# Softmax contexts of a causal attention: two full quads of key blocks per group in the third and fourth query chunk

## The chip, the cores and the metric

One core of a Trainium2 chip runs the whole program in one launch. The metric is the device time of an execution in microseconds (us); lower is better. The kernel before has a median of 1731.21 us over three runs (1731.05 to 1731.81).

## The reference, cut to what matters

The program is two layers of a small network on one sequence of 2048 tokens with 128 features: a state-space mixer, a first attention with a mixture of experts, a second attention, and a second mixture of experts. The change touches both attentions, which share one piece of code. Each has 16 heads of 8 features, is causal, and computes

```python
scores = jnp.einsum('bhqd,bhkd->bhqk', q, k)
scores = jnp.where(causal, scores, neg)
attn = jax.nn.softmax(scores, axis=-1)
ctx = jnp.einsum('bhqk,bhkd->bhqd', attn, v)
```

over 2048 queries and 2048 keys per head (the second attention writes the same with other names and scales after the mask). "Context" below is `ctx`: the probabilities times the values, with a column of ones beside the values that yields the sums of the softmax.

## The kernel before, in words

**Stages.** TensorE, VectorE, ScalarE, GpSimd and SyncE each run one instruction stream: mixer, attention 0, experts 0, attention 1, experts 1. They meet at semaphores. An attention has a prologue (projections, first row maxima) and then 16 heads. Two heads form a pair; the code of a pair is written out for the kinds "first", "mid" and "last" (`ORDERS`, lines 676 to 678), and "mid" is a loop of six pairs (line 1204). In a pair, b is 0 for the first head and 1 for the second.

**Work of a head.** The 2048 queries are cut into four chunks of 512 (c = 0 to 3), the keys into blocks of 128; four key blocks are a quad. Scores are stored keys by queries. For chunk c there is one diagonal quad (masked, with the parts left of the diagonal left out) and c full quads, so a head has four diagonal and six full quads. `SCORES` (lines 599 to 605) lists 36 score pieces, numbered 0 to 35: per chunk three for the diagonal quad and four for each full quad. In that order the full quads are f0 (pieces 6 to 9), f1 (13 to 16), f2 (17 to 20), f3 (24 to 27), f4 (28 to 31) and f5 (32 to 35).

- TensorE makes a score piece in one of three PSUM banks (`scores`, lines 1125 to 1133: L1129 is the product, L1132 adds the mask). Piece p+3 reuses the bank of piece p, so L1127 waits until ScalarE has read piece p.
- ScalarE takes the exponential of each piece into SBUF (`exp_piece`, L1301), in order. A full quad's probabilities go to one of four buffers (`NF`), a diagonal one's to one of two; line 1299 waits until the context that read the buffer last is done.
- TensorE multiplies the probabilities with the values (`context`, lines 1135 to 1152, L1148): four key blocks, each on its own group of 32 columns of the array and its own 32 partitions of one PSUM bank, in f32; one such f32 product appears in the trace as two matmuls, so a full quad is eight. All quads of a chunk are summed in that bank.
- When the last group of a chunk is done, ScalarE copies the bank out (`read_context`, L1292); the next chunk's diagonal group waits for that (L1140).
- In the same streams the row maxima of the next heads are found: TensorE makes 34 "max" pieces per head (`ring_piece`, L1117) into a ring of four PSUM banks, VectorE reduces each (`max_read`, L1389 for masked parts, L1392 for others). A piece waits until VectorE has read the one four before it (`ring_wait`). After the last of them, number 33, VectorE reduces and splits the result in five chained steps (`ring_read`, L1443 to L1447); TensorE then transposes it (the "maxrow" piece: L1120 waits for the split, L1121 is the transpose). VectorE copies it out (L1449), SyncE stores it to DRAM and loads it as rows of the next head's operands (lines 948 to 952).
- Once per pair TensorE also adds the four context groups of the pair before ("sum", L1158) and transposes them ("turn", L1165), and VectorE divides (L1454 to L1466). GpSimd copies values of the next head (L985) and adds two heads' contexts (L1000).

**Who sets the order.** `step_order` (lines 639 to 669) writes TensorE's order out for every head: for t = 0 to 35 it emits score piece t+3, then as many max pieces as the vector time planned up to t asks for, then the context group whose `SET_SLOT` is t. `SETS` (lines 610 to 612) is the list of groups: one quad each, ten per head. `SET_END` is the last score piece of a group, and `SET_SLOT` equals it. In a head of a mid pair the order from piece 16 on is, with S a score piece, m a max piece, a plus a piece of the next head, and C the contexts (for b = 0 a "turn" stands between m32 and S18):

```
S16 m31 S17 m32 S18 m33 S19 C(f1) S20 S21 m0 S22 m1 S23 maxrow m2 C(f2) S24 m3 S25 m4 S26 C(diagonal 3)
S27 m5 S28 m6 S29 m7 S30 m8 C(f3) S31 m9 m10 S32 S33 m11 S34 m12 C(f4) S35 m13 S0+ m14 S1+ m15 S2+ m16 C(f5)
```

The first head has no turn. In the last pair the maxima of b = 0 are made within 21 steps and m33 stands after S21, and b = 1 has score pieces and contexts only. The semaphore `context_done` counts groups; `sets_done`, `SET_OF` and `CHUNK_SET` turn a quad or a chunk into that count for ScalarE, SyncE and GpSimd.

Of the kernel before, what the change touches and what calls it, by code (L numbers as in the profile page):

```python
# [37 lines left out]
def program(nc, a, out):  # L38

    with ExitStack() as ctx:  # L40
# [568 lines left out]

        SETS = []  # L610
        for c in range(NC):
            SETS += [(c, [("diagonal", c)])] + [(c, [("full", c * (c - 1) // 2 + f)]) for f in range(c)]
        NS_H = len(SETS)
        SET_OF = {q: n for n, (_, quads) in enumerate(SETS) for q in quads}
        SET_END = [max(p for p, x in enumerate(SCORES) if x[2:] in quads) for _, quads in SETS]
# [1492 lines left out]
```

How the kernel before makes its waits and increments, by code:

```python
        def dve_link(e, ins):  # L116
            counts["dve"] += 1
            ins.then_inc(dve_step, 1)
            e.wait_ge(dve_step, counts["dve"])
# [1 line left out]
        def act_link(e, ins):  # L121
            counts["act"] += 1
            ins.then_inc(act_step, 1)
            e.wait_ge(act_step, counts["act"])
# [1 line left out]
        def pool_link(e, ins):  # L126
            counts["pool"] += 1
            ins.then_inc(pool_step, 1)
            e.wait_ge(pool_step, counts["pool"])
# [97 lines left out]
        def constants_pool(e):  # L227
            e.memset(ident[:, :], 0.0).then_inc(consts_zeroed, 1)
            e.wait_ge(consts_zeroed, 1)
            e.affine_select(out=ident[:, :], in_=ident[:, :], compare_op=ALU.not_equal, fill=1.0, base=0,
                            pattern=[[-1, P]], channel_multiplier=1).then_inc(consts_ready, 1)
            e.memset(xm[:, :, 0:3], 0.0).then_inc(consts_ready, 1)
            for m, v in ((ident_bf[:, :], 0.0), (mask_q[:, :], 0.0), (tri_bf[:, :], 1.0), (mask_k[:, :], 0.0), (select[:, :, :], 0.0),
                         (sum_groups[:, :], 0.0), (ones_bf[:, :], 1.0)):
                e.memset(m, v).then_inc(consts_zeroed, 1)
            e.wait_ge(consts_zeroed, 8)
            e.affine_select(out=ident_bf[:, :], in_=ident_bf[:, :], compare_op=ALU.not_equal, fill=1.0, base=0,
                            pattern=[[-1, P]], channel_multiplier=1).then_inc(consts_ready, 1)
            e.affine_select(out=mask_q[:, 2 * CW - P:], in_=mask_q[:, 2 * CW - P:], compare_op=ALU.is_ge, fill=NEG, base=0,
```

## Time and profile before

| what | value |
|---|---|
| median of three runs | 1731.21 us (1731.05 to 1731.81) |
| the profiled execution's own time | 1732.06 us |
| its span, first to last instruction | 1730.3 us |
| mean granted TensorE clock over the span | 0.911 of full speed |
| TensorE matmul busy | 1489.2 us, 86% |
| VectorE busy | 1262.9 us, 73% |
| ScalarE busy | 939.7 us, 54% |
| GpSimd busy | 441.4 us, 26% |
| DMA | 88.42 MB, mean 51 GB/s |

The profiled execution took 1.76 us more than its span, and 0.85 us more than the median of the runs. Shares of the span are averages over five stages with different limits; the two attentions, from about 418 to 845 us and from about 1077 to 1504 us, are half of it. In the trace a matmul's duration includes its way through the array, so matmuls overlap; the distance from one start to the next start is what a matmul holds the engine for.

### The profile page before, as it was taken

The page shows a single profiled execution, that of the slowest core. Times are in us where ns is not written, and L with a number is a line of the kernel's source. Part 1 is how long each engine was busy: PE and PEld are TensorE (multiplying, and loading weights), DVE is VectorE, ACT ScalarE, POOL GpSimd, SP SyncE. Part 2 cuts the span into 40 slices and gives each one's busy share as a digit, 9 for nine tenths or more (in the row PEclk, how much of TensorE's full clock was granted, in tenths as well). Part 3 has the DMA queues.
Part 4 walks back from the last instruction along what each step waited for, and adds up shares of the span by engine and source line. Part 5 has one row for each costly group of instructions (what it writes and reads, how often), then busy time and mean ns, then how long its engine had stood idle before and what let it go on. Part 6 is the DMA issues. An engine that isn't in the chain of part 4 may idle for free.

```text
span 1730.3 us, 29298 instructions
## 1 busy us (share of the span) xinstructions
PE 1489.2 (86%) x8522; PEld 691.0 (40%) x8522; DVE 1262.9 (73%) x2865; ACT 939.7 (54%) x1851; POOL 441.4 (26%) x304
## 2 busy tenths in 40 slices
PE   5767566679999999999738568999999999889998
PEld 2222222342343333433337532333434333356665
DVE  8699999658888888886282167888888888044444
ACT  4743333234777777777613242777777777641121
POOL 6479989311110011000125350000110001100000
PEclk9878899975999999999858865999999999879999
DMA  3112222023112112110074243121121111000001
GB/s 79 40 53 81 74 72 75 0 78 76 44 43 55 42 41 54 38 48 16 32 214 61 53 102 83 30 57 43 41 55 38 47 42 28 1 19 19 18 18 34
DMA packets 64436, 88.42 MB, mean 51 GB/s; under 512 B 13656, under 2 KB 47648, under 8 KB 64224
## 3 DMA queue, kind: packets, MB, share of 16 engines
q1 hardware_dynamic: 62320, 83.37, 17.0%
q0 software_dynamic: 2048, 4.20, 1.8%
q8 instruction: 35, 0.57, 0.1%
q14 instruction: 33, 0.27, 0.1%
HBM read 74.36 MB, written 13.17 MB: 51 GB/s over the span
## 4 chain that ended last, share of the span: by engine, by line
PE 69%; DVE 19%; ACT 6%; POOL 2%; issue 2%; DMA 1%; DVEq 0%; SPq 0%; POOLq 0%; ACTq 0%
PE psum_a L1148 16%; PE psum_a L1129 15%; PE psum_b L1117 13%; DVE arena L589 6%; DVE arena L556 4%; PE psum_b L1904 3%; PE psum_a L1904 3%; PE psum_a L309 2%; PE psum_b L1913 2%; ACT psum_a L480 2%; PE psum_a L1913 2%; POOL arena L1656 2%; PE psum_a L1132 2%; DVE extra L1392 1%; ACT arena L1301 1%
## 5 line engine op out<-in xcount | busy, mean ns | idle before, releaser
L1301 ACT ACTIVATE arena<-psum_a 128x512 f32<-128x512 f32 (+3 forms) x1280 | 594.1, 539 | 136.7 <-PE psum_a L1129 72.1
L1392 DVE TENSOR_REDUCE extra<-psum_b 128x1 f32<-128x512 f32 x768 | 488.2, 684 | 59.3 <-PE psum_b L1117 50.9
L1129 PE MATMUL psum_a<-arena 75*128 75x512 bf16 (+3 forms) x1280 | 417.1, 353 | 3.2 <-ACT arena L1301 1.8
L1117 PE MATMUL psum_b<-arena 72*128 72x512 bf16 (+2 forms) x1234 | 399.9, 362 | 3.3 <-DVE extra L1392 2.3
L1148 PE MATMUL psum_a<-arena,extra 128*32 128x512 f32 (+5 forms) x2944 | 312.5, 508 | 1.8 <-ACT arena L1301 1.4
L1389 DVE CUSTOM_DVE_ANT_0 extra<-psum_b,mask_q 128x128 bf16<-128x128 f32 (+3 forms) x512 | 225.1, 487 | 41.5 <-PE psum_b L1117 28.3
L1129 PEld LDWEIGHTS psum_a<-arena 75*128 75x128 bf16 x1280 | 119.1, 98 | 280.6 <-ACT arena L1301 206.7
L1000 POOL TENSOR_TENSOR arena<-arena 128x512 f32<-128x512 f32 x64 | 81.5, 1273 | 399.0 <-ACT arena L1292 268.1
L294 POOL TENSOR_TENSOR arena<-arena,extra 128x1024 f32<-128x1024 f32 x48 | 170.8, 3570 | 41.1 <-DVE arena L589 28.9
L1117 PEld LDWEIGHTS psum_b<-arena 72*128 72x128 bf16 x1234 | 114.3, 99 | 104.8 <-DVE extra L1392 13.6
L1148 PEld LDWEIGHTS psum_a<-arena,extra 128*32 128x32 f32 x2944 | 82.2, 108 | 119.6 <-ACT arena L1301 51.2
L1292 ACT ACTIVATE arena<-psum_a 128x512 f32<-128x512 f32 x128 | 76.4, 597 | 93.8 <-PE psum_a L1148 93.8
L394 PE MATMUL psum_b<-arena,ident 128*128 128x512 f32 x192 | 103.9, 682 | 16.3 <-DVE arena L566 10.9
L985 POOL COPY extra<-arena 128x128 f32 (+1 forms) x32 | 9.6, 302 | 406.7 <-PE psum_a L1148 406.7
L1132 PE MATMUL psum_a<-mask_k,ident_bf 128*128 128x128 bf16 x512 | 100.7, 222 | 0.0
L480 ACT ACTIVATE psum_a<-arena,a_neg 128x1024 f32<-128x1024 f32 x32 | 35.8, 1118 | 108.4 <-DVE arena L589 108.4
L384 PE MATMUL psum_a<-arena,select 96*128 96x512 bf16 x64 | 21.0, 412 | 66.2 <-DVE arena L556 64.9
L556 DVE TENSOR_TENSOR arena<-arena,psum_a 128x2048 f32<-128x2048 f32 x32 | 72.4, 2263 | 1.6 <-PE psum_a L384 1.6
L394 PEld LDWEIGHTS psum_b<-arena,ident 128*128 128x128 f32 x192 | 41.6, 221 | 65.1 <-issue 48.1
L1904 PE MATMUL psum_a<-arena 128*128 128x512 f32 x144 | 66.4, 605 | 0.0
L1904 PE MATMUL psum_b<-arena 128*128 128x512 f32 x144 | 64.8, 592 | 0.0
L1132 PEld LDWEIGHTS psum_a<-mask_k,ident_bf 128*128 128x128 bf16 x512 | 51.0, 100 | 32.0 <-issue 1.6
(321 smaller groups left out, 1743.6 us busy)
## 6 DMA issues: line engine op xcount, KB each, us to landing
arena<-q_parts SPq DMA_DIRECT2D x186, 96.0 KB
arena<-k_parts SPq DMA_DIRECT2D x186, 96.0 KB
extra<-c_rows SPq DMA_DIRECT2D x32, 512.0 KB, 3.5
arena<-in_L_ffn_fc_w_dram SPq DMA_DIRECT2D x32, 256.0 KB, 4.9
k_parts<-arena SPq DMA_DIRECT2D x40, 128.0 KB, 2.4
q_parts<-arena SPq DMA_DIRECT2D x24, 128.0 KB, 2.4
arena<-in_L_ffn_w_dram SPq DMA_DIRECT2D x24, 128.0 KB, 2.1
expert_outputs<-arena SPq DMA_DIRECT2D x16, 128.0 KB, 1.8
```

Of the source, the lines that this page charges most:

```text
L294: e.tensor_tensor(hc[step % 2][m], hs[step % 2][:, m, :], c_rows[step % NCB], ALU.mult).then_inc((hc0_done, hc1_done)[m], 1)
L394: i = e.matmul(psum_b[:, m * HALF + c * CW:m * HALF + (c + 1) * CW], ident[:, :], hc[step % 2][m][:, c * CW:(c + 1) * CW], start=(step % N ...
L556: e.tensor_tensor(dBu[step % 2], du[:, :, h * HALF:(h + 1) * HALF], psum_a[:, 0:HALF].unsqueeze(1).to_broadcast([P, NM, HALF]), ALU.mult). ...
L589: e.tensor_tensor_scan(hs[step % 2][:, m, :], (dA0, dA1[step % 2])[m], dBu[step % 2][:, m, :], start, ALU.mult, ALU.add).then_inc(scan_don ...
L1117: m = e.matmul(ps[:, at:at + width], s.mq[0:ROWS, b, i * P:(i + 1) * P], s.mk[0:ROWS, b, c * CW:c * CW + width], start=True, stop=True)
L1129: m = e.matmul(score_bank(p)[:, at:at + width], s.ek[0:ROWS + 3, b, j * P:(j + 1) * P], s.eq[0:ROWS + 3, b, (c + 1) * CW - width:(c + 1) * ...
L1132: m = e.matmul(score_bank(p)[:, at:at + P], ident_bf[:, :], mask_k[:, :], start=False, stop=True)
L1148: m = e.matmul(context_bank[32 * g:32 * g + 32, left:right], s.vs[:, b, j, :], probabilities(s, b, kind, quad, k, CW)[:, left:right], star ...
L1301: m = e.activation(probabilities(s, b, kind, quad, k, width), score_bank(p)[:, at:at + width], ACT.Exp)
L1389: m = e.tensor_tensor_reduce(unread[:, at:at + length], ps[:, at:at + length], mask_q[:, 2 * CW - length:], 1.0, NEG, ALU.add, ALU.max, s. ...
L1392: m = e.tensor_reduce(s.mpart[:, i, c:c + 1], ps[:, at:at + length], AX.X, ALU.max)
L1904: i = e.matmul(ps[:, (KH * m + k) * CW:(KH * m + k + 1) * CW], w[:, b, k * P:(k + 1) * P], xfT[:, c * CW:(c + 1) * CW], start=True, stop=True)
```

## The change

The list of groups is built with up to two full quads in one group. For chunk 2 both full quads (f1, f2) form one group; for chunk 3 the first (f3) stays alone and the other two (f4, f5) form one. Chunk 1 has one full quad, and the diagonal quads stay groups of their own. A head has eight groups in place of ten.

```diff
         SETS = []
         for c in range(NC):
-            SETS += [(c, [("diagonal", c)])] + [(c, [("full", c * (c - 1) // 2 + f)]) for f in range(c)]
+            full = [("full", c * (c - 1) // 2 + f) for f in range(c)]
+            SETS += [(c, [("diagonal", c)])] + [(c, full[max(0, at - 1):at + 1]) for at in range((c + 1) % 2, c, 2)]
         NS_H = len(SETS)
```

All that follows from `SETS` changes with it: the slot of C(f1) in TensorE's order (after m33 and S19) becomes empty and f1's matmuls stand in front of f2's in the slot after m2; the slot of C(f4) (after m12) becomes empty and f4's matmuls stand in front of f5's after m16. The counts of `context_done` follow.

## Rows read from the trace of the kernel before

**Rows 1.** The page: busy us, share of the span and instructions by engine

```profile
PE 1489.2 (86%) x8522; PEld 691.0 (40%) x8522; DVE 1262.9 (73%) x2865; ACT 939.7 (54%) x1851; POOL 441.4 (26%) x304
```

**Rows 2.** Attention 0: window, length, PE, PEld, DVE, ACT, POOL busy, PEclk, DMA

```profile
423.00:842.00 419.00, 415.28 (x3017) 163.49 (x3016) 340.27 (x920) 325.16 (x697) 43.29 (x45) 1.00 0.15 39
```

**Rows 3.** Timeline of GpSimd, 580 to 690 us: start, length, engine, line, operation

```profile
609.21 0.29 POOL L985 COPY extra<-arena 128x128 f32 x1 [25.40 <-PE psum_a L1148]
...
662.67 0.29 POOL L985 COPY extra<-arena 128x128 f32 x1 [25.40 <-PE psum_a L1148]
```

**Rows 4.** Timeline of TensorE, a head with b = 1, pieces 19 to 24

```profile
620.17 0.38 PE L1129 MATMUL psum_a<-arena 75*128 75x512 bf16 x1
620.48 1.07 PE L1148 MATMUL psum_a<-arena,extra 128*32 128x512 f32 x8
621.48 0.60 PE L1129 MATMUL psum_a<-arena 75*128 75x512 bf16 x2
...
622.93 0.22 PE L1121 MATMUL psum_b<-ident_bf,extra 128*128 128x128 bf16 x1
...
623.30 1.06 PE L1148 MATMUL psum_a<-arena,extra 128*32 128x512 f32 x8
624.30 0.39 PE L1129 MATMUL psum_a<-arena 75*128 75x512 bf16 x1
```

**Rows 5.** Timeline of VectorE, the same head

```profile
619.50 1.89 DVE L1392 TENSOR_REDUCE extra<-psum_b 128x1 f32<-128x512 f32 x3 [0.21 <-PE psum_b L1117]
...
622.30 0.17 DVE L1447 TENSOR_TENSOR extra<-extra 128x16 bf16<-128x16 f32 x1
```

**Rows 6.** Timeline of ScalarE, the same head, pieces 16 to 19

```profile
619.28 2.09 ACT L1301 ACTIVATE arena<-psum_a 128x512 f32<-128x512 f32 x4 [0.32 <-PE psum_a L1129]
```

**Rows 7.** Timeline of TensorE, a head with b = 0, pieces 19 to 24

```profile
647.92 1.07 PE L1148 MATMUL psum_a<-arena,extra 128*32 128x512 f32 x8
...
650.46 0.23 PE L1121 MATMUL psum_b<-ident_bf,extra 128*128 128x128 bf16 x1
...
650.86 1.06 PE L1148 MATMUL psum_a<-arena,extra 128*32 128x512 f32 x8
651.86 0.39 PE L1129 MATMUL psum_a<-arena 75*128 75x512 bf16 x1
```

**Rows 8.** Timeline of VectorE, the same head, end of the split

```profile
650.22 0.18 DVE L1447 TENSOR_TENSOR extra<-extra 128x16 bf16<-128x16 f32 x1
```

**Rows 9.** Timeline of TensorE, a diagonal group and the score piece behind it

```profile
612.88 0.75 PE L1148 MATMUL psum_a<-arena,extra 128*32 128x320 f32 x12
613.57 0.39 PE L1129 MATMUL psum_a<-arena 75*128 75x512 bf16 x1
```

**Rows 10.** Timeline of TensorE, a head with b = 0, from C(f4) to C(f5)

```profile
604.96 1.06 PE L1148 MATMUL psum_a<-arena,extra 128*32 128x512 f32 x8
605.96 0.39 PE L1129 MATMUL psum_a<-arena 75*128 75x512 bf16 x1
...
606.40 0.38 PE L1129 MATMUL psum_a<-arena 75*128 75x512 bf16 x1
...
608.93 0.39 PE L1129 MATMUL psum_a<-arena 75*128 75x512 bf16 x1
```

**Rows 11.** Timeline of ScalarE over the same stretch, pieces 31 to 34

```profile
603.54 2.31 ACT L1301 ACTIVATE arena<-psum_a 128x512 f32<-128x512 f32 x4 [0.78 <-PE psum_a L1129]
```

**Rows 12.** Timeline of VectorE over the same stretch, m13 to m16

```profile
606.60 2.48 DVE L1392 TENSOR_REDUCE extra<-psum_b 128x1 f32<-128x512 f32 x4 [0.26 <-PE psum_b L1117]
```

**Rows 13.** Timeline of TensorE, attention 1, last pair, b = 0

```profile
1470.86 0.22 PE L1121 MATMUL psum_b<-ident_bf,extra 128*128 128x128 bf16 x1 [1.31 <-DVE extra L1447]
```

**Rows 14.** Timeline of VectorE, the same head, the read of m33

```profile
1468.93 0.69 DVE L1392 TENSOR_REDUCE extra<-psum_b 128x1 f32<-128x512 f32 x1 [0.29 <-PE psum_b L1117]
```

**Rows 15.** Timeline of ScalarE, the very last head, pieces 31 to 35

```profile
1497.95 2.06 ACT L1301 ACTIVATE arena<-psum_a 128x512 f32<-128x512 f32 x4 [0.33 <-PE psum_a L1129]
1500.35 0.60 ACT L1301 ACTIVATE arena<-psum_a 128x512 f32<-128x512 f32 x1 [0.33 <-PE psum_a L1129]
```

## The prediction, made before the changed kernel ran

> **What bounds the kernel now.** I read the page first, to place the change. TensorE is busy for 86% of the span, VectorE for 73%, ScalarE for 54% [rows 1]. These are averages over five stages, so I cut out the heads of an attention. There TensorE is busy in 415.3 of 419 us, at a granted clock of 1.00, that is at the 2.4 GHz level; VectorE in 340, ScalarE in 325 [rows 2]. The engine that the change touches is the bound of the stage. GpSimd's copy (L985), once at the same place of each pair, gives the length of a pair of heads: 662.67 - 609.21 = 53.46 us [rows 3]. TensorE's timeline of one pair then shows where it waits in a full-looking stage. Almost nowhere: its matmuls start one behind the other at 0.22 us for 512 columns of bf16 (two in 0.60 us, the first of them 0.38 long [rows 4]). The places to look at are those where it is close to waiting, since a gain stops there.
>
> **What a group costs.** The matmul before C(f1) starts at 620.17 and would let the next start at 620.39; the group starts at 620.48 and the next score piece at 621.48 [rows 4]. So a full quad holds the engine for 1.09 us: 0.09 to get in and 1.00 to run and get out.
>
> **What the second quad of a merged group costs.** No group of two full quads is in the trace. From below: a diagonal group, whose fullest column group has 320 columns in place of 512, takes 613.57 - 612.88 = 0.69 us [rows 9], 0.31 less for 192 columns less, so 512 columns more cost 0.83. From above: 1.00, if the second quad starts only when the first has left the array. Nothing lets it be less, as the matmuls are the same. Four times the 0.22 of a bf16 matmul is 0.88. I take 0.87, near the lower end, since the diagonal group already runs two blocks behind each other on one column group without a visible gap. A merge then saves TensorE at most 1.09 - 0.87 = 0.22 us of its own time, and 64 merges (2 sites, 16 heads, 2 attentions) save 14 us at most.
>
> The Trainium skill (TensorEngine Tiling (Array Packing), section "Key Properties") says that a change of the tiling mode drains the array, while tiles of one mode run independently. By that rule, with nothing else in play, the sum is the 14 us just named; the trace agrees on the price of a switch (0.22 us).
>
> **Site A, f1 joins f2: the cover that goes.** C(f1) stands between m33 and the transpose of maxrow (L1121). VectorE starts its five-step split when it has read m33, and m33 is issued ahead of C(f1), so VectorE gets nothing sooner. TensorE now spends the 1.09 us of C(f1) while the split runs. Without it TensorE comes to the transpose early and stands still there, and the matmuls of f1 come after the wait, not under it.
> - b = 0 in a mid pair. The split ends at 650.22 + 0.18 = 650.40 [rows 8] and the transpose starts at 650.46, 0.06 behind it [rows 7]. It is already VectorE that releases it. Taking C(f1) (647.92 [rows 7]) away gains nothing. The group behind the transpose starts at 650.86 as before and is 0.87 longer: **+0.87 us**. 6 heads per attention.
> - b = 1, and the first head, which has no turn for VectorE. The split ends at 622.30 + 0.17 = 622.47 [rows 5], so the transpose can start at 622.53 where it starts at 622.93 now [rows 4]. Of the 1.09 us only 0.40 is gained: **+0.47 us**. 8 heads per attention. ScalarE is the next to be late, but is covered: S21 needs piece 18, which ends at about 619.28 + 2 x 0.50 + 0.60 = 620.88 (four pieces in 2.09 us [rows 6], one alone 0.60 [rows 15]); TensorE would want S21 at 620.61. These 0.3 us put its arrival at the transpose at 621.84 + 0.3 = 622.1, still ahead of 622.53.
> - Last pair, b = 0. Here m33 comes after C(f1). TensorE waits 1.31 us for the split [rows 13]. VectorE could read m33 up to 0.29 us sooner [rows 14], no more, as it is busy before: +0.87 - 0.29 = **+0.58**. 1 head per attention. The bounds are +0.87 and -0.22.
>
> **Site B, f4 joins f5.** No split stands here. TensorE gains 0.22, less what it meets without C(f4) (604.96 [rows 10]). ScalarE's four pieces 31 to 34 end at 603.54 + 2.31 = 605.85 [rows 11], piece 33 about 0.50 sooner. S0+ (606.40 [rows 10]) needs piece 33 (605.35, and 0.06 as between split and transpose) and would be wanted at 605.31; S1+, wanted half a microsecond after S0+, needs piece 34 (605.91). So about 0.1 us is lost: **-0.12 us**. 14 heads per attention. Bounds: -0.26 and 0.00 by the second quad's. VectorE is no obstacle: it reads m13 to m16 in 2.48 us [rows 12], a ring of four holds them, and the reads now fall under the longer group, behind which S3 moves from 608.93 [rows 10] to 608.81.
> In the last three places (site B of the last pair's b = 0, both sites of the last head) there are no max pieces, and TensorE waits for ScalarE. A context starves ScalarE: the last of four pieces starts at about 1497.95 + 3 x 0.49, the next at 1500.35 [rows 15], 0.94 later where the pace is 0.49, so 0.45 lost. One such loss goes, the other grows by 0.87: **+0.42** each.
>
> **Edits at nothing.** The semaphore waits and counts change in number only: a context waits for the exponential of its last piece, which the score piece in front of it has already waited for. f1's buffer is held until C(f1+f2), the slot before piece 24, and is used again at piece 32. SyncE and GpSimd wait for the last group of a head, which stays the last. The row maxima's way through DRAM begins at the transpose and ends at S0+, which comes 0.2 us sooner after it; 622.93 to a next head's S0+ is some 9 us, of which this is 2%.
>
> **The sum**, per attention: 6 x 0.87 + 8 x 0.47 + 0.58 - 14 x 0.12 + 3 x 0.42 = 5.22 + 3.76 + 0.58 - 1.68 + 1.26 = 9.14 us; two attentions 18.3. A mid pair grows by 0.87 + 0.47 - 0.24 = 1.10, to 54.56 us. The profiled execution took 1732.1 us, span 1730.3, and would take 1750.4; it stands 0.9 above the median of the runs, so I forecast a median of 1749.5, 1.1% slower. About 0.2%, 3.5 us, is what a measurement of this kernel can tell from no change.
>
> **Rivals.**
> - *The switch is all that counts (faster).* TensorE is full, so each of 64 merges pays its 0.22 us: 1717.2. For it: rows 2, and the 0.22 in rows 4. Against it: the transpose is 0.06 behind the split already [rows 7, 8]. It decides if, without C(f1), the transpose starts more than 0.87 us sooner than now. This is the time that the rule of the Trainium skill named above would give. 6%.
> - *VectorE's split ends sooner (no change).* If VectorE, by whatever pull of TensorE's order, ended the split as much sooner as C(f1) was long, ScalarE's 0.3 us would be all that is left at site A: about +0.1 in 14 heads. Per attention 1.4 - 1.7 + 1.8 = 1.5, together 3 us: 1734. Against it: m33 is issued ahead of C(f1). With the chance that the list does not merge what it says (it gives 8 groups, so hardly), 5%.
> - *The second quad doesn't overlap the first (slower still).* 1.00 in place of 0.87 in 64 places adds 8.3 us: 1757.8. For it: no row shows two full quads together. Against it: the diagonal group. 9%.
> - My forecast: 80%.
>
> **How the numbers follow.** The lower bound of the second quad (0.83) takes 2.6 us off, and if the losses at ScalarE come out at nothing another 2.8: 1744. The upper end takes in most of the third rival: 1757. Faster 0.06, same 0.05, slower 0.89.
>
> **What would show it.** Right: TensorE idle before L1121 for VectorE's L1447, about 0.95 us in b = 0 and 0.4 in b = 1, in place of 0.06 and nothing; a merged group of 16 matmuls, 1.87 us from its start to the next score piece; a pair of 54.6 us; m33's read and the split as far behind m33 as now; TensorE's busy share of the heads down from 99% to about 97%. Wrong: a transpose that starts well over 0.5 us sooner behind m33 than now, or a pair of 53.46 us or less.

## The result and the profile after

| | kernel before | changed kernel |
|---|---|---|
| median | 1731.51 us | 1756.3 us |
| lowest to highest | 1731.05 to 1734.92 | 1753.4 to 1760.03 |
| ratio to before (95%) | | 1.0131 [1.0113, 1.0148] |
| profiled execution / its span | 1732.1 / 1730.3 | 1755.63 / 1753.9 |

The changed kernel is slower by 1.3%. The forecast was 1749.5 us in a range of 1744 to 1757: the sign and the range held, and the point lies 6.8 us low. In the changed kernel every line behind 612 has moved by one: the transpose is L1122, a score matmul L1130, a context matmul L1149, VectorE's last step of the split L1448, GpSimd's copy L986.

The page of the changed kernel, its first part and the shares by engine of the chain that ended last:

```profile
span 1753.9 us, 29297 instructions
...
PE 1494.2 (85%) x8521; PEld 693.2 (40%) x8522; DVE 1258.4 (72%) x2865; ACT 930.7 (53%) x1851; POOL 441.7 (25%) x304
...
PE 64%; DVE 23%; ACT 6%; issue 3%; POOL 2%; DMA 1%; DVEq 0%; SPq 0%; POOLq 0%; ACTq 0%
```

No engine has more to do than in [rows 1]. But VectorE now holds 23% of the chain, where it held 19% in the kernel before, and TensorE 64% where it held 69%. The same attention's heads, cut out as in [rows 2]:

```profile
423.00:842.00 419.00, 408.41 (x2958) 161.38 (x2956) 340.98 (x922) 311.81 (x678) 42.06 (x44) 0.99 0.15 39
```

TensorE is busy for 408.4 of 419 us, 97.5%, where it was 99.1%. A stage that had no idle time has some 10 us of it. Next, GpSimd's copy at the place of [rows 3]:

```profile
614.14 0.29 POOL L986 COPY extra<-arena 128x128 f32 x1 [26.09 <-PE psum_a L1149]
...
668.64 0.29 POOL L986 COPY extra<-arena 128x128 f32 x1 [26.09 <-PE psum_a L1149]
```

A pair takes 668.64 - 614.14 = 54.50 us in place of 53.46. Site A with b = 0, TensorE's timeline (it answers to [rows 7]):

```profile
650.46 0.75 PE L1149 MATMUL psum_a<-arena,extra 128*32 128x320 f32 x12
...
654.75 0.22 PE L1133 MATMUL psum_a<-mask_k,ident_bf 128*128 128x128 bf16 x1
655.73 0.23 PE L1122 MATMUL psum_b<-ident_bf,extra 128*128 128x128 bf16 x1 [0.77 <-DVE extra L1448]
655.82 0.39 PE L1118 MATMUL psum_b<-arena 72*128 72x128 bf16 x2
656.13 1.92 PE L1149 MATMUL psum_a<-arena,extra 128*32 128x512 f32 x16
657.99 0.39 PE L1130 MATMUL psum_a<-arena 75*128 75x512 bf16 x1
```

Nothing of TensorE starts between 654.75 and 655.73. The transpose is put down to L1448, the last step of VectorE's split, and this is VectorE's timeline of the same moment (it answers to [rows 8]):

```profile
653.91 0.68 DVE L1393 TENSOR_REDUCE extra<-psum_b 128x1 f32<-128x512 f32 x1
...
655.50 0.17 DVE L1448 TENSOR_TENSOR extra<-extra 128x16 bf16<-128x16 f32 x1
```

The split ends at 655.67 and the transpose starts 0.06 behind it, as in the kernel before. What is missing is the 1.09 us of C(f1), under which the split used to run. The merged group then takes 657.99 - 656.13 = 1.86 us from its start to the next score piece: 1.00 and 0.86. With b = 1 (it answers to [rows 4, 5]) the wait is shorter:

```profile
623.12 0.75 PE L1149 MATMUL psum_a<-arena,extra 128*32 128x320 f32 x12
...
627.48 0.23 PE L1122 MATMUL psum_b<-ident_bf,extra 128*128 128x128 bf16 x1 [0.19 <-DVE extra L1448]
...
627.88 1.93 PE L1149 MATMUL psum_a<-arena,extra 128*32 128x512 f32 x16
629.74 0.39 PE L1130 MATMUL psum_a<-arena 75*128 75x512 bf16 x1
```

Site B (it answers to [rows 10]; the group of f3 and the merged one of f4 and f5):

```profile
661.72 1.06 PE L1149 MATMUL psum_a<-arena,extra 128*32 128x512 f32 x8
...
666.52 1.93 PE L1149 MATMUL psum_a<-arena,extra 128*32 128x512 f32 x16
668.38 0.39 PE L1130 MATMUL psum_a<-arena 75*128 75x512 bf16 x1
```

From the group of the first row to the score piece of the last row: 6.66 us, where the kernel before takes 608.93 - 602.12 = 6.81. Taken the same way, from the diagonal group to the score piece behind the merged group, site A takes 7.53 us with b = 0 (before 651.86 - 645.17 = 6.69) and 6.62 with b = 1 (before 624.30 - 618.17 = 6.13). The three groups of the kernel before from which this counts:

```profile
602.12 1.07 PE L1148 MATMUL psum_a<-arena,extra 128*32 128x512 f32 x8
...
618.17 0.75 PE L1148 MATMUL psum_a<-arena,extra 128*32 128x320 f32 x12
...
645.17 0.75 PE L1148 MATMUL psum_a<-arena,extra 128*32 128x320 f32 x12
```

Over the whole kernel, the times that TensorE stood idle ahead of the transpose (us in total, times, longest):

```profile
PE psum_b L1122 <- DVE extra L1448: 19.9, 32, 1.9
```

All 32 transposes wait now, two of them in the prologues; in the kernel before 4 did, for 6.2 us together. The longest wait is in the last pair (it answers to [rows 13]):

```profile
1489.75 0.27 PE L1122 MATMUL psum_b<-ident_bf,extra 128*128 128x128 bf16 x1 [1.92 <-DVE extra L1448]
1489.95 3.64 PE L1149 MATMUL psum_a<-arena,extra 128*32 128x512 f32 x16
```

The group behind this wait is the same as at 656.13, but takes 3.64 us and not 1.92. The stretches 1488 to 1496 and 1496 to 1503 (length; busy time of PE, PEld, DVE, ACT, POOL; granted clock; DMA) tell why:

```profile
1488.00:1496.00 8.00, 6.25 (x33) 1.67 (x33) 1.65 (x7) 2.73 (x7) 0.00 (x0) 0.57 0.01 3
```

```profile
1496.00:1503.00 7.00, 6.10 (x42) 1.79 (x41) 0.00 (x0) 5.94 (x13) 0.00 (x0) 1.00 0.00 0
```

The granted clock stands at 0.57 in the first, which is near the lower of its two levels, 1.2 GHz, and at 1.00, the 2.4 GHz level, in the second. This was in no step of the forecast.

**Where the 23.6 us went.** A head is measured from its first score matmul to the next head's:

| head of an attention | before | changed | |
|---|---|---|---|
| b = 1, heads 1 to 13 (7) | 25.91 | 26.24 | +0.33 |
| b = 0, heads 2 to 12 (6) | 27.56 | 28.26 | +0.70 |
| b = 0, last pair, clock held | 27.08 | 27.99 | +0.91 |
| very last head, to its last score, clock held | 21.24 | 21.73 | +0.49 |
| from there to ScalarE's copy behind the last group | 2.21 | 3.46 | +1.25 |

That is 7 x 0.33 + 6 x 0.70 + 0.91 + 0.49 + 1.25 = 9.2 us per attention, 18.3 for both. The first heads are shorter by 1.2 us together (27.82 + 27.68 to 27.49 + 26.82). That belongs to the same change, at least in part: measured so, a head loses its own C(f4), but the merged group that takes it in stands in the next head. So the change itself made about 17.1 us. Falls of TensorE's granted clock account for 5.9 us more of this profile: 1.7 in a mid head of the first attention, 1.6 in its very last head, 2.6 in the last pair of the second attention. The sum is 23.0; the rest is the stage ahead of the first attention (1.2 longer) and the one between the two (0.8 shorter), which also differ between two profiles of one kernel.

### The profile page after: what moved, and what is told of

The parts are those of the page before. It is cut to its first block, busy times and chain, and to the rows that moved or that the text cites. A ratio compares the mean times of both kernels' runs of the same rounds, so it can differ in the third digit from the quotient of the medians.

```text
span 1753.9 us, 29297 instructions
## 1 busy us (share of the span) xinstructions
PE 1494.2 (85%) x8521; PEld 693.2 (40%) x8522; DVE 1258.4 (72%) x2865; ACT 930.7 (53%) x1851; POOL 441.7 (25%) x304
## 4 chain that ended last, share of the span: by engine, by line
PE 64%; DVE 23%; ACT 6%; issue 3%; POOL 2%; DMA 1%; DVEq 0%; SPq 0%; POOLq 0%; ACTq 0%
PE psum_a L1149 16%; PE psum_a L1130 12%; PE psum_b L1118 11%; DVE arena L589 6%; DVE extra L1393 4%; DVE arena L556 4%; PE psum_a L1905 4%; PE psum_b L1905 4%; PE psum_a L309 2%; PE psum_b L1914 2%; ACT psum_a L480 2%; POOL arena L1657 2%; PE psum_a L1914 2%; ACT arena L1302 1%; PE psum_a L1133 1%
## 5 line engine op out<-in xcount | busy, mean ns | idle before, releaser
L1302 ACT ACTIVATE arena<-psum_a 128x512 f32<-128x512 f32 (+3 forms) x1280 | 584.8, 548 | 99.4 <-PE psum_a L1133 55.6
L1130 PE MATMUL psum_a<-arena 75*128 75x512 bf16 (+3 forms) x1280 | 419.5, 354 | 6.3 <-ACT arena L1302 1.7
L1149 PE MATMUL psum_a<-arena,extra 128*32 128x512 f32 (+5 forms) x2944 | 304.4, 514 | 2.5 <-ACT arena L1302 2.2
L1130 PEld LDWEIGHTS psum_a<-arena 75*128 75x128 bf16 x1280 | 121.6, 98 | 284.7 <-ACT arena L1302 151.1
L1149 PEld LDWEIGHTS psum_a<-arena,extra 128*32 128x32 f32 x2944 | 89.5, 109 | 135.4 <-issue 75.8
L986 POOL COPY extra<-arena 128x128 f32 (+1 forms) x32 | 9.5, 301 | 417.0 <-PE psum_a L1149 417.0
L1456 DVE COPY arena<-psum_b 128x512 f32<-128x512 f32 x16 | 10.9, 682 | 77.1 <-PE psum_b L1159 77.1
```

What stands on the lines that cost most here:

```text
L1130: m = e.matmul(score_bank(p)[:, at:at + width], s.ek[0:ROWS + 3, b, j * P:(j + 1) * P], s.eq[0:ROWS + 3, b, (c + 1) * CW - width:(c + 1) * ...
L1149: m = e.matmul(context_bank[32 * g:32 * g + 32, left:right], s.vs[:, b, j, :], probabilities(s, b, kind, quad, k, CW)[:, left:right], star ...
L1302: m = e.activation(probabilities(s, b, kind, quad, k, width), score_bank(p)[:, at:at + width], ACT.Exp)
```

## The experiments

The median of the kernel before was 1731.5 us in the first comparison and 1735.3 to 1736.3 in the later ones, so that only ratios within one comparison are used. Pairs are read from GpSimd's copy at the place of [rows 3].

**Each merge alone.** The first kernel merges only f1 with f2, the second only f4 with f5:

```diff
-            SETS += [(c, [("diagonal", c)])] + [(c, full[max(0, at - 1):at + 1]) for at in range((c + 1) % 2, c, 2)]
+            SETS += [(c, [("diagonal", c)])] + [(c, full[i:j]) for i, j in ((), ((0, 1),), ((0, 2),), ((0, 1), (1, 2), (2, 3)))[c]]
```

> Nine groups: f1 and f2 merged, f4 and f5 apart as before. Theory W (the wait for VectorE's split takes the place of C(f1)): +0.87 us for b = 0, +0.47 for b = 1, +0.42 to 0.58 in the last heads: about 20 us over the kernel before, 1751, a pair of 53.46 + 1.34 = 54.8 us; the fall of the granted clock that the changed kernel shows twice in its attentions may add 2 to 5 us. Theory B (a burst of two quads starves ScalarE or VectorE, wherever it stands): half of the changed kernel's loss, about 12 us, 1744. Theory T (TensorE simply full, a switch saved): 1731 - 7 = 1724.

```diff
+            SETS += [(c, [("diagonal", c)])] + [(c, full[i:j]) for i, j in ((), ((0, 1),), ((0, 1), (1, 2)), ((0, 1), (1, 3)))[c]]
```

> Nine groups: f4 and f5 merged, f1 and f2 apart as before. Theory W: -0.12 us in 28 heads and +0.42 in four: 1.7 us less than the kernel before, 1730, a pair of 53.46 - 0.24 = 53.2 us, no fall of the clock inside the attentions. Theory B: the other half of the loss, about 12 us more, 1744. Theory T: 1724.

The copy in the kernel with f1 and f2 merged, and then in the one with f4 and f5 merged:

```profile
613.75 0.29 POOL L986 COPY extra<-arena 128x128 f32 x1 [26.26 <-PE psum_a L1149]
...
668.56 0.29 POOL L986 COPY extra<-arena 128x128 f32 x1 [26.25 <-PE psum_a L1149]
```

```profile
611.84 0.29 POOL L986 COPY extra<-arena 128x128 f32 x1 [25.32 <-PE psum_a L1149]
...
665.15 0.29 POOL L986 COPY extra<-arena 128x128 f32 x1 [25.33 <-PE psum_a L1149]
```

f1 with f2 alone: 1757.49 us, 1.0131 [1.0108, 1.0155] of before, a pair of 54.81 us. f4 with f5 alone: 1738.1 us, 1.0020 [1.0005, 1.0036], a pair of 53.31. The pairs came as expected (+1.35 and -0.15 against 53.46): the whole loss is at site A. But the second kernel was to be 1.7 us faster and was 3.5 slower by its ratio. Its profile, of an execution some 5 us above its median, has a fall of the granted clock in each last pair (1.4 and 1.7 us), so falls also occur without a merge at site A. And the first head of its second attention took 30.65 us, where the profiles of the kernel before have 27.6 and 27.7. The clock is behind that too. Here are 8 us that start some 7 us after the first score of that head, in the kernel before and then in this one (the figure behind POOL is the granted clock):

```profile
1085.00:1093.00 8.00, 8.00 (x62) 3.43 (x60) 7.17 (x13) 6.46 (x15) 0.00 (x0) 1.00 0.01 2
```

```profile
1089.00:1097.00 8.00, 8.00 (x35) 3.15 (x37) 4.72 (x8) 4.15 (x9) 0.00 (x0) 0.50 0.01 2
```

Of the fourteen profiles four have 0.50 there, and first heads of 30.65 to 31.82 us (one of them a kernel with ten groups, below); ten have 1.00, and 26.3 to 27.7. A rise of the clock that comes later there costs some 4 us, then, whatever the grouping; what delays it stays open.

**The transpose one place later.** If the wait for the split is what costs, it goes when the transpose comes behind the merged group. One number in `step_order` moves it, first in the changed kernel, then in the kernel before:

```diff
-                queue.insert(min(found + 2, len(queue)), ("maxrow", 0, 1))
+                queue.insert(min(found + 3, len(queue)), ("maxrow", 0, 1))
```

> The changed kernel, with the transpose of maxrow one place later, behind the merged group f1+f2 (after S24). Theory W: the group now runs while VectorE splits; the wait is gone, what is left is ScalarE's 0.3 us against the 0.22 us saved at each site A: 1731 + 3 = 1734 at most, a pair of 53.2 to 53.5 us, the clock at full speed through the attentions. Theory B: the burst is still there, so the time stays near 1756. Theory T predicts 1717.

> The kernel before (ten groups) with the same later transpose, the control of the run above. Theory W: only the 0.08 us for which the transpose waits in a head with b = 0 goes: 14 heads, about 1 us, 1730.5. Any other theory: no difference, 1731.5.

TensorE's timeline of the changed kernel with the later transpose, at the place of 656.13 above:

```profile
649.15 1.93 PE L1149 MATMUL psum_a<-arena,extra 128*32 128x512 f32 x16
651.00 0.39 PE L1130 MATMUL psum_a<-arena 75*128 75x512 bf16 x1
651.23 0.22 PE L1122 MATMUL psum_b<-ident_bf,extra 128*128 128x128 bf16 x1
```

The transpose carries no idle time; over the kernel 4 of them wait, 7.4 us together, where 32 did. Eight groups: 1736.06 us, 1.0013 [0.9998, 1.0029], a pair of 53.16. Ten groups: 1733.08, 0.9992 [0.9977, 1.0007], a pair of 53.36. So the place of one transpose takes the changed kernel from 1.3% slower to within 0.13% of the kernel before, and by itself is worth nothing with ten groups. The wait is the cause of the loss.

It also shows what a merge is worth without the wait. Four merges in a pair bring 53.36 - 53.16 = 0.20 us, and not 4 x 0.22 = 0.88. Half of that sum is site A's, and there, with b = 0, the distance from one diagonal group to the next is 652.26 - 644.49 = 7.77 us with eight groups and 652.58 - 644.82 = 7.76 with ten: nothing. ScalarE's timeline of that stretch says where it goes, with eight groups and then with ten:

```profile
646.91 2.90 ACT L1302 ACTIVATE arena<-psum_a 128x512 f32<-128x512 f32 x7 [0.20 <-PE psum_a L1130]
651.22 0.60 ACT L1293 ACTIVATE arena<-psum_a 128x512 f32<-128x512 f32 x1 [1.41 <-PE psum_a L1149]
```

```profile
647.24 1.08 ACT L1301 ACTIVATE arena<-psum_a 128x512 f32<-128x512 f32 x2 [0.20 <-PE psum_a L1129]
648.99 1.92 ACT L1301 ACTIVATE arena<-psum_a 128x512 f32<-128x512 f32 x5 [0.67 <-PE psum_a L1129]
651.54 0.60 ACT L1292 ACTIVATE arena<-psum_a 128x512 f32<-128x512 f32 x1 [0.64 <-PE psum_a L1148]
```

With ten groups ScalarE rests 0.67 us while C(f1) runs and TensorE never has to wait for it. With eight it works 2.90 us without a break and then rests 1.41 behind the long group. TensorE gets its score pieces through no faster than ScalarE empties them; that this takes up the whole 0.44 us of the site's two switches in a pair is read from the rows, not tried by itself.

**The changed kernel again, and its wait filled.** The same kernel once more; and the same with matmuls whose results nothing reads put ahead of the transpose, into the bank that it then fills (four in the heads with b = 0, where the wait is long, and one in those with b = 1; the code's b is that of the next head), to see whether TensorE standing still costs more than its idle time:

> The changed kernel once more, for a second profile. Theory W: the pair is 54.5 us again and the waits at the transpose are the same; if falls of the granted clock inside the attentions are what the rest of the loss comes from, they are there again, perhaps elsewhere and in another number, and each costs about half its length. If the rest is of another kind, the clock does not fall again.

```diff
                     e.wait_ge(s.maxrow_split, h + 1)
...
+                    for _ in range(4 if b else 1):
+                        e.matmul(ps, s.mq[0:ROWS, b, 0:P], s.mk[0:ROWS, b, 0:CW], start=True, stop=True)
```

> The changed kernel, with matmuls that nobody reads in front of the transpose's wait, into the bank that the transpose overwrites: four of 0.22 us where the wait is 0.95, one where it is 0.4. Theory W with clock: the wait itself stays, so the pair stays at 54.5 us or grows by 0.1, but TensorE has work in it, and the clock does not fall in the attentions: 2 to 5 us less than the changed kernel beside it, about 1751 to 1753. If the clock has nothing to do with the wait: the same time as the changed kernel or a little more.

Again: 1754.97 us, 1.0116 [1.0095, 1.0137], with four falls of the clock in the profile, two in each last pair, 1.4 to 1.6 us each. Filled: 1760.27, 1.0137 [1.0107, 1.0166], a pair of 54.51. The filling cost the mid pairs nothing, which shows that the wait there is pure idle time, and the last pair's b = 0 heads came out at 27.92 us without a fall in front of their transpose. But the total did not fall by the 2 to 5 us expected; its profile has a first head of 31.77 us, with the late rise of the clock. This run decides nothing on the clock.

**f3 and f4 in place of f4 and f5.** If the wait and ScalarE's lateness are what counts, other partners should do better. Nine groups: f3 joins f4, in the slot of C(f4), f1 and f2 stay apart, and the transpose is the later one.

```diff
+            SETS += [(c, [("diagonal", c)])] + [(c, full[i:j]) for i, j in ((), ((0, 1),), ((0, 1), (1, 2)), ((0, 2), (2, 3)))[c]]
```

> Nine groups, f3 and f4 merged in the slot of C(f4), where the pieces behind it are the short diagonal ones of the next head, f5 alone, f1 and f2 alone, transpose one place later. Theory W and the steps of the prediction: 0.22 us saved in each head, no split near it, ScalarE a little late: a pair of 53.46 - 0.3 = 53.1 to 53.0 us, 4 to 6 us less than the kernel before, 1726. Theory B: 1744.

1730.93 us, 0.9981 [0.9966, 0.9995], a pair of 662.67 - 609.62 = 53.05 us: 0.31 less than ten groups with the same transpose, for two merges, and so most of the 2 x 0.22. By the ratio the kernel is 3.3 us faster than the kernel before, where 4 to 6 were expected.

**The last pair filled.** TensorE's granted clock fell in the last pairs of every attention of the changed kernel. To hold it, six unread matmuls go ahead of the last pair's transpose, and one behind each score piece of the very last head, in the changed kernel and in the kernel before:

```diff
+                    for _ in range(fill):
+                        e.matmul(ps, s.mq[0:ROWS, b, 0:P], s.mk[0:ROWS, b, 0:CW], start=True, stop=True)
...
+                        if kind == "last" and b == 1:
...
+                            e.matmul(ring(LAST_SUM), s.mq[0:ROWS, 0, 0:P], s.mk[0:ROWS, 0, 0:CW], start=True, stop=True)
```

> The changed kernel with matmuls that nobody reads in the last pair alone: six in front of the transpose's wait there, and one of 0.22 us behind each score piece of the very last head, where TensorE waits for ScalarE. Theory C (the falls of the granted clock in the last pair come from TensorE standing still there): no fall in the last pair, whose two heads take 27.9 to 28.1 and 21.8 to 22 us, in place of 27.96 to 30.5 and 21.75 to 23.4; some 3 to 5 us less than the changed kernel, 1751 to 1752 in a run that is otherwise alike. If the falls stay, they come from something else, and the time stays near 1755.

> The kernel before with the same fillers, the control. Theory C: the last pair stays at 27.1 and 21.5 us without a fall, no more than 1 us off the kernel before. If fillers help as much here as in the changed kernel, the falls are nothing that the change brings.

The stretch 1486 to 1491 around the transpose, in the changed kernel and then in the one with its last pair filled:

```profile
1486.00:1491.00 5.00, 3.00 (x21) 1.21 (x23) 3.62 (x12) 2.64 (x7) 0.00 (x0) 0.79 0.00 0
```

```profile
1486.00:1491.00 5.00, 4.38 (x33) 1.52 (x30) 3.12 (x10) 2.10 (x6) 0.00 (x0) 1.00 0.01 2
```

Changed and filled: 1758.08 us, 1.0143 [1.0117, 1.0168]. Before and filled: 1741.46, 1.0048 [1.0027, 1.0068], 8 us slower where no more than 1 was expected. At the transpose the filling did what it was for: both b = 0 heads took 27.92 us, with a granted clock of 1.00 where it had fallen, and the merged group behind it took 1.92 us and not 3.64. In the very last head it missed: the unread matmuls stand in the way of the work, which took 25.12 and 26.76 us (the second with a fall of the clock) where 21.8 to 22 were expected, and 25.55 in the kernel before where it had 21.24. The two medians lie 16.6 us apart, against 20 to 25 unfilled; part of that is the price of the unread matmuls, which is not the same in both, so it is no clean measure of the clock.

**Eight groups in another way.** The same number of groups, but the third chunk's diagonal with f1, and f3 with f4, f2 and f5 apart, and the later transpose:

```diff
-            full = [("full", c * (c - 1) // 2 + f) for f in range(c)]
-            SETS += [(c, [("diagonal", c)])] + [(c, full[max(0, at - 1):at + 1]) for at in range((c + 1) % 2, c, 2)]
+            quads = [("diagonal", c)] + [("full", c * (c - 1) // 2 + f) for f in range(c)]
+            SETS += [(c, quads[i:j]) for i, j in (((0, 1),), ((0, 1), (1, 2)), ((0, 2), (2, 3)), ((0, 1), (1, 3), (3, 4)))[c]]
```

> Eight groups again, but chosen by the steps of the prediction: the diagonal quad of chunk 2 joins f1 in the slot of C(f1), so the cover between m33 and the transpose grows; f4 joins f3 in the slot of C(f4); f2 and f5 stay alone; transpose one place later. Two switches of 0.2 us saved per head, ScalarE a little late at both: a pair of 52.7 to 53.0 us, 4 to 7 us less than the kernel before. If a group of two quads costs as such, or if the diagonal quad's later place starves the copy of chunk 1, it is slower than the kernel before.

And the kernel before itself, in the place of a changed one, as a measure of what such a comparison can tell:

> The kernel before, for a second profile: whether the granted clock falls in its last pairs too. Theory C in its strict form: it has the same waits there, only shorter (1.3 us at the transpose in place of 2.1), so a fall is rarer; none or one in two attentions, where the changed kernel had two and four.

The copy in the kernel with the other eight groups:

```profile
607.43 0.30 POOL L986 COPY extra<-arena 128x128 f32 x1 [24.98 <-PE psum_a L1149]
...
660.20 0.30 POOL L986 COPY extra<-arena 128x128 f32 x1 [24.97 <-PE psum_a L1149]
```

A pair takes 52.77 us, 0.69 less than before and 0.59 less than ten groups with the later transpose. The heads with b = 1 take 25.63 us (before 25.91), those with b = 0 27.14 (27.56), so that the mid heads of both attentions give 2 x (7 x 0.28 + 6 x 0.42) = 9.0 us. The median is 1732.67, 0.9992 [0.9977, 1.0007]: no change that can be told, where 4 to 7 us less were expected. The kernel before against itself gives 1.0000 [0.9984, 1.0015], and its profile has no fall of the clock in either attention. The other's has three, one in the first attention and two in the second, with last pairs of 27.28 + 23.87 and 28.91 + 23.76 us where the kernel before has 27.08 + 21.24, and a first head of 31.48 us, with the late rise of the clock. The last pairs took back (27.28 + 23.87 - 48.32) + (28.91 + 23.76 - 48.32) = 7.2 of the 9 us.

**The last pair apart.** The last run keeps these groups in the first and the mid pairs and gives every quad its own group in the last pair, as the kernel before has it:

```diff
+        QUAD_END = {q: max(p for p, x in enumerate(SCORES) if x[2:] == q) for q in SET_OF}
...
-                    if SET_SLOT[n] == t:
+                    if apart:
+                        order += [("context", n, i + 1) for i, q in enumerate(SETS[n][1]) if QUAD_END[q] == t]
+                    elif SET_SLOT[n] == t:
...
-                m.then_inc(s.context_done, 1)
+                if done:
+                    m.then_inc(s.context_done, 1)
```

> As the run with the diagonal quad of chunk 2 joined to f1 and f3 to f4, in the first and the mid pairs, but every quad by itself in its old slot in the last pair, where TensorE waits for ScalarE anyway. Theory W: a mid pair of 52.8 us, the last pair as in the kernel before, 27.1 and 21.5 us. Theory C (the standing still of a merged last pair is what lets the granted clock fall): no fall there. About 4.5 us saved per attention, 9 us less than the kernel before, a ratio of 0.995. If the falls in the last pair come from something else, they stay, 1.6 us each.

GpSimd's copy, and then TensorE at the last pair's transpose in the second attention:

```profile
607.03 0.29 POOL L989 COPY extra<-arena 128x128 f32 x1 [24.98 <-PE psum_a L1155]
...
659.80 0.29 POOL L989 COPY extra<-arena 128x128 f32 x1 [24.98 <-PE psum_a L1155]
```

```profile
1460.18 0.22 PE L1125 MATMUL psum_b<-ident_bf,extra 128*128 128x128 bf16 x1 [1.31 <-DVE extra L1455]
```

1723.19 us (1722.19 to 1725.95), 0.9931 [0.9917, 0.9944] of the kernel before: faster than both kernels, by 13 us against the one before where 9 were expected. The pair stays at 52.77 us, the last pair is back at 27.08 and 21.24 in the first attention, and the only fall is one of 1.3 us behind the 1.31 us wait of the second. The two profiles lie 1730.3 - 1722.0 = 8.3 us apart, and the mid heads (9.0) less that fall (1.3) give 7.7 of it. The fastest runs of the two lie 1730.89 - 1722.19 = 8.7 us apart. The other 4 to 5 us are the kernel before's own: its median was 1736.3 us in this comparison, where the first one had 1731.5. Part of such a difference can be seen in its second profile, which is 3.0 us longer than the first with the same mid and last heads: the first score of its first attention comes at 421.9 and not at 418.2 us. So 0.7% is measured and 0.5% explained.

## Why the prediction was right, and where it was not

**What held.** The loss was forecast as a wait that takes the place of the work removed, and that is what the later transpose takes away again. Its terms at their places, from the rows shown above:

| term | forecast | measured |
|---|---|---|
| second quad of a merged group | 0.87 | 0.86 |
| site A, b = 0 | +0.87 | 7.53 - 6.69 = +0.84 |
| site A, b = 1 | +0.47 | 6.62 - 6.13 = +0.49 |
| site B | -0.12 | 6.66 - 6.81 = -0.15 |
| a mid pair | 54.56 | 54.50 |
| TensorE's busy share in the heads | about 97% | 97.5% |
| both last heads to the copy behind the last group, with the longer group from the head before | 0.87 + 1.00 + 0.84 = +2.71 | 0.91 + 0.49 + 1.25 = +2.65 |

The idle time shown ahead of the transpose is smaller than forecast, 0.77 and 0.19 us where 0.95 and 0.4 were named, because the forecast counted from where the next matmul could start (654.75 + 0.06) and the row counts from the modelled end of the one before (654.75 + 0.22). The time lost is the same.

**The term that was missing.** The sum of 18.3 us stands against about 17.1 of the same kind. The profile has 23.6, and what the sum does not hold is above all TensorE's granted clock: 5.9 us of that execution passed into falls to the 1.2 GHz level. The failed step is "last pair, b = 0": it costed the longer wait as time in which TensorE does nothing (+0.58), at an unchanged clock, and the sum did the same everywhere. What the rows show in its place: TensorE stands still for 1.92 us, the 16 matmuls behind it take 3.64 us in place of 1.92, and the stretch behind them (1496 to 1503 above) runs at the 2.4 GHz level again. With f1 and f2 merged in the last pair and nothing put into the wait, 8 of 8 attentions in the profiles taken have a fall in the last pair; with other quads merged there, 5 of 6, though the wait at the transpose is 1.31 us there as in the kernel before; with ten groups there, 2 of 8, and both of those right behind a wait of 1.31 us. Several of the falls are in the very last head, which has no transpose. A fall costs 1.3 to 2.6 us. That merged groups in the last pair make falls likelier is what these counts and the last run support, and the longer wait at the transpose is not all there is to it; what decides a single one, such as the fall behind a wait of only 0.77 us at 710.2 in a mid head of the changed kernel (the other such heads have none), stays open. Filling the waits, the direct test, cost more than it gave back. That 1756.3 us still lies inside the range is in part luck: the upper end was set for a dearer second quad, which did not come, and what took up the room was the clock.

**The rivals.** "The switch is all that counts" (1717.2) is out: TensorE waits at the transpose in 32 of 32 places. It is out even without that wait, since then four merges in a pair bring 0.20 us and not 0.88. The Trainium skill (TensorEngine Tiling (Array Packing), section "Key Properties") has a change of the tiling mode drain the array; the lead into and out of a group agrees with it (0.09 us ahead of it, and 1.00 - 0.87 = 0.13 behind), but the price of 0.22 us is read from the trace, and a switch saved was time saved only where neither VectorE nor ScalarE was the next to be late. "VectorE's split ends sooner" (1734) is out: from m33's matmul to the transpose it takes 655.73 - 652.68 = 3.05 us with b = 0, and took 650.46 - 647.40 = 3.06 before (m33 in the kernel before and in the changed one):

```profile
647.40 0.38 PE L1117 MATMUL psum_b<-arena 72*128 72x512 bf16 x1
```

```profile
652.68 0.38 PE L1118 MATMUL psum_b<-arena 72*128 72x512 bf16 x1
```

"The second quad doesn't overlap" (1757.8) gives nearly the median that was measured, and is wrong all the same: the quad took 0.86 us and the mid pair 54.50, where it needed 1.00 and 55.1. Only the rows tell these two apart.

## What to carry to other kernels

Before work is merged or moved later, look for a chain on another engine that starts ahead of it and is waited for behind it: the removed 1.09 us were the cover of that chain, and moving its consumer (one number in a list) was worth 1.2% of the kernel. Ask then which engine is next to be late, for a saved switch counts only up to there. And where a stage runs out, with less work beside each wait, keep the groups small: the same regrouping gave nothing with the last pair in it and 0.5 to 0.7% without.

## What the runs showed of the hardware

- A context quad in 32-column tiles takes 1.00 us from its start to the next score piece, and a second one directly behind it 0.86.
- TensorE's granted clock fell to the 1.2 GHz level behind waits of 0.77 to 1.93 us at the transpose, and in the very last head, which has no such wait, though the engine was at work ahead of them, and was back at the 2.4 GHz level in the next stretch. The same group took 3.64 us in place of 1.92.
- The first head of the second attention took 26.3 to 27.7 us in ten profiles and 30.65 to 31.82 in four. In the four the granted clock was still 0.50 over the 8 us in which it was 1.00 in the ten.
- The median of the kernel before moved by 0.3% between comparisons. A smaller difference can only be told against runs of the same comparison.
